# Opening maxima of two cross attentions: the last third of the scores folded in on TensorE and ScalarE

## Chip, cores and metric

One Trainium2 chip. The program runs on 8 cores, each with its own 2 of 16 batches; no core exchanges data with another. The metric is the device time of one execution, in microseconds, of the slowest core.

## The reference, cut to what matters

A decoder: self attention, cross attention to a context of 1,500 keys of 64 channels, feed-forward, a mixture of 8 experts (top 2), a second cross attention to the same context, and a second mixture (top 1). Per batch there are 56 query rows of 128 channels and 16 heads. The two cross attentions are the parts that the change touches:

```python
a = softmax(einsum('bshd,bthd->bhst', q, k) * D ** (-0.5))          # over t = 1500 keys
o = einsum('bhst,bthd->bhsd', a, v)
```

The softmax subtracts the largest score of each row (a query of a head) before the exponential. In the kernel each cross attention has 2 x 16 x 56 = 1,792 such rows of 1,500 scores in all, and the largest score of a row is found by computing the row's scores once with the queries down the partitions and reducing them.

## The kernel before, in words

The kernel is written out engine by engine: each of the five engines has a list of instructions in one fixed order, and semaphores tie them together. What an engine does next is settled by its list, so a wait holds up everything behind it on the same engine.

**CrossAttention** (instances `xa0` and `xa1`) works in four units, w = 0 to 3, each one batch and eight heads (448 query columns). A unit has three steps of four key tiles (125 keys each). For each tile TensorE makes the scores with keys down the partitions (`pe_scores`), ScalarE exponentiates them (L798), and one step later TensorE multiplies by the values (`pe_values`, L1042 in xa0, L1244 in xa1). Before a unit starts, the negated maximum of each row must stand as an extra operand row, so that the matmul of the scores subtracts it. The maxima of unit w + 1 are made beside unit w: `pe_max` (L690) writes 500 scores of a block of query rows to one of three PSUM banks, and VectorE reduces them (L833, `dve_max`). `pe_max` number n waits until reduction n - 3 is done (`mx_read`). Which tile carries one of them is in `MAX_AT`; for xa0's first unit the slots are (1,1,0,1), (1,0,1,1), (1,1,0,1), after three ahead of the first tile.

**The opening.** The maxima of unit 0 have nothing to hide behind. `pe_first_max(n)` (L656) writes all three 500-wide thirds of a block to three banks (`FIRST_BANKS` 0 and 3: banks 0 to 2 or 3 to 5), and `dve_first_max(n)` (L822) reduces 1,500 columns at once. There are four blocks (128 rows in xa0, 112 in xa1), two sets of banks. When the fourth is reduced, TensorE transposes the 4 columns of maxima (L705, `pe_max_rows`) and ScalarE writes them negated into the operand in four instructions (L783, `act_max_rows`), for which the first tile waits (`row_done`).

In xa0 the queries are made in four chunks (`pe_queries` L970; ScalarE copies L985; VectorE's low part L993; GpSimd copies L1000, `pool_queries`), between the first maxima. Keys are in `YH` (high part) and `YLM` (low part). In xa1 queries and keys are `Q` and `KS`.

**Background** (`bg`) prepares keys and values in 18 jobs in one order, `kkkkyyykkyyyvvvvvv`: k makes xa1's keys (TensorE L517, ScalarE L538), y turns the context for xa0 (TensorE L528, ScalarE writes YH at L544, VectorE writes YLM at L553), v makes xa1's values (TensorE L521, ScalarE L542). Jobs have PSUM banks in `BANKS`; a job waits until the previous job of its bank has been read, by ScalarE (`high_done`) and, for y, by VectorE too (`low_done`). In the cross attention, `jobs_at` lists places (step, tile, before or after the values) at which one job is issued. TensorE and ScalarE take the next job of the whole list there. VectorE takes part only in y jobs, and takes the next y job:

```python
def take(self, engine, n):
    at = self.at[engine]
    self.at[engine] = at + n
    return [(k, *job) for k, job in enumerate(self.jobs)
            if engine != "dve" or job[0] == "y"][at:at + n]
```

At each tile VectorE's list has the maxima of that tile's slot first and the background's y half last. Before the change jobs k4 and k5 are issued by TensorE between the third and fourth first reduction, and `jobs_at` of xa0 is ((0, 2, 0), (1, 1, 0), (1, 1, 1)): y3, y4, y5. Once y5 is written, `pe_max` 9 and later (unit 2 is the other batch) may start.

`keep_clock` (L116) issues dummy matmuls that keep TensorE's clock up where it would idle.

Of the kernel before, what the change touches and what calls it, by code (L numbers as in the profile page):

```python
# [458 lines left out]
class Background:  # L459
# [7 lines left out]

    BANKS = {"k": (1, 6, 0, 1, 0, 1), "y": (1, 0, 4, 2, 2, 2), "v": (3, 5, 3, 7, 7, 7)}
    ORDER = "kkkkyyykkyyyvvvvvv"
# [146 lines left out]
class CrossAttention:  # L616
# [16 lines left out]
    ROW_BANK, SPREAD_AT = 2, 128  # L633
    FIRST_BANKS = (0, 3)

    def __init__(self, K, name, scale, layer, bg, jobs_at=()):
        self.K, self.scale, self.layer, self.bg, self.jobs_at = K, scale, layer, bg, jobs_at
        s = lambda x: K.sem(f"{name}_{x}")
        self.mx_mm, self.mx_read = s("max_scores_done"), s("max_scores_read")
        self.first_mm, self.first_max = s("first_max_scores_done"), s("first_max_done")  # L640
        self.mx_done, self.mt_done, self.row_done = s("max_done"), s("max_transposed"), s("max_rows_done")
        self.sc_done, self.exp_done = s("scores_done"), s("exp_done")
        self.pv_done, self.zb_done = s("values_done"), s("z_spread_done")
        self.u_done = s("unit_done")


    def pe_first_max(self, pe, n):

        nc, K, b = self.K.nc, self.K, self.layer.FIRST_BLOCKS[n]
        for r in self.layer.max_ready(0, b):  # L650
            pe.wait_ge(*r)
        if n >= 2:
            pe.wait_ge(self.first_max, n - 1)
        for k in range(NKC):
            rows, keys = self.layer.max_operands(0, b, k)
            last = nc.tensor.matmul(K.ps[0:self.layer.BLOCK, self.FIRST_BANKS[n % 2] + k, 0:KC], rows, keys, start=True, stop=True)  # L656
        last.then_inc(self.first_mm, 1)

# [158 lines left out]
    def dve_first_max(self, dve, n):  # L817
        nc, K, b = self.K.nc, self.K, self.layer.FIRST_BLOCKS[n]
        dve.wait_ge(self.first_mm, n + 1)
        bank = self.FIRST_BANKS[n % 2]  # L820
        rows = slice(0, self.layer.BLOCK)
        nc.vector.tensor_reduce(K.xa_MX[rows, b:b + 1], K.ps[rows, bank:bank + NKC, 0:KC], axis=AX.XY,  # L822
                                op=ALU.max).then_inc(self.first_max, 1)

    def dve_max(self, dve, n):
        nc, K = self.K.nc, self.K
        w, i = self.max_of(n)
        rows = slice(0, self.layer.BLOCK)
# [50 lines left out]
class FoldedLayer:  # L879
# [227 lines left out]
class StackedLayer:  # L1107
# [19 lines left out]
    def __init__(self, K, wq, wq_loaded, bq, neg_low, own_row, xT, x_ready, oT, keys_ready):  # L1127
# [291 lines left out]
def build(nc, d, out, K):  # L1419
# [37 lines left out]
    flat = lambda t: t.rearrange(f"p {' '.join('abcd'[:len(t.shape) - 1])} -> p ({' '.join('abcd'[:len(t.shape) - 1])})")  # L1457
    K.hT = Arena(flat(exps)).take(2, NF, T)
    queries = Arena(flat(K.U))
# [55 lines left out]
                      oT[:, :, :], m_done, [(ylm_filled, 1), (qm_cleared, 1)], (bg.high_done, n_y), (bg.low_done, bg.lows[n_y]),  # L1515
                      [(bg.mm_done, bg.after("y", NKC)), (bg.mm_done, bg.after("y", 2 * NKC))])
    xa0 = CrossAttention(K, "xa0", 32 ** -0.5, xl0, bg, ((0, 2, 0), (1, 1, 0), (1, 1, 1)))
    xa0_out = Project(K, XO[:, :], [x], row("a2_li1_b"), [(xl0.vbias[:, c:c + 1].broadcast_to([128, T]), chunks(A2[1])[:, c, :]) for c in range(4)]
# [21 lines left out]
    with nc.Block() as block:  # L1540
# [43 lines left out]
        def _(pool):  # L1584
# [46 lines left out]
        def _(pe):  # L1631
# [150 lines left out]
        def _(dve):  # L1782
# [155 lines left out]
```

## Time and profile before

| | us |
|---|---|
| median of 3 runs | 202.95 (202.88 to 204.18) |
| the profiled execution | 203.32 |
| span of its slowest core | 201.5 |
| spans of the eight cores | 199.9 to 201.5 |
| PE busy in the span | 189.1 (94%) |
| ScalarE (ACT) busy | 114.9 (57%) |
| VectorE (DVE) busy | 108.2 (54%) |
| GpSimd (POOL) busy | 54.6 (27%) |

The time of an execution is the span of the slowest core and 1.8 us around it. PE is TensorE's matmuls and PEld its weight loads. TensorE's granted clock is 1.000 on every core. A busy share is an average over the whole span; what bounds a stage is read from that stage's rows.

### The profile page before, as it was taken

The page shows a single profiled execution, that of the slowest core. Times are in us where ns is not written, and L with a number is a line of the kernel's source. Part 1 is how long each engine was busy: PE and PEld are TensorE (multiplying, and loading weights), DVE is VectorE, ACT ScalarE, POOL GpSimd, SP SyncE. Part 2 cuts the span into 40 slices and gives each one's busy share as a digit, 9 for nine tenths or more (in the row PEclk, how much of TensorE's full clock was granted, in tenths as well). Part 3 has the DMA queues.
Part 4 walks back from the last instruction along what each step waited for, and adds up shares of the span by engine and source line. Part 5 has one row for each costly group of instructions (what it writes and reads, how often), then busy time and mean ns, then how long its engine had stood idle before and what let it go on. Part 6 is the DMA issues. An engine that isn't in the chain of part 4 may idle for free.

```text
span 201.5 us, 4265 instructions; the slowest of 8 cores (199.9 to 201.5 us)
## 1 busy us (share of the span) xinstructions
PE 189.1 (94%) x1701; PEld 144.7 (72%) x1701; DVE 108.2 (54%) x240; ACT 114.9 (57%) x280; POOL 54.6 (27%) x58
## 2 busy tenths in 40 slices
PE   8889899989899999999998899989999998989995
PEld 8866657747575665645488899878678786769994
DVE  5267678896563765501044362369798884123421
ACT  2238598337774576555344664532877768852662
POOL 5605646620089993000011300142000000103000
PEclk9999999999999999999999999999999999999999
DMA  6999960000000599981993000299300000000000
GB/s 104 265 270 300 279 226 3 2 0 3 0 0 2 115 193 226 207 177 54 361 286 137 0 5 0 80 335 289 134 3 0 3 3 2 3 0 3 0 0 11
DMA packets 3602, 20.58 MB, mean 102 GB/s; under 512 B 545, under 2 KB 1045, under 8 KB 2431
## 3 DMA queue, kind: packets, MB, share of 16 engines
q1 hardware_dynamic: 3583, 20.32, 36.7%
q8 instruction: 13, 0.21, 0.5%
q14 instruction: 6, 0.05, 0.1%
HBM read 15.65 MB, written 0.06 MB: 78 GB/s over the span
## 4 chain that ended last, share of the span: by engine, by line
PE 70%; DVE 11%; DMA 7%; ACT 3%; issue 3%; POOL 2%; SPq 2%; DVEq 0%
PE ps L1042 10%; DMA arena<-in_ctx 7%; PE ps L690 7%; PE ps L1330 7%; PE ps L1321 7%; PE ps L1035 6%; PE ps L1036 5%; PE ps L1244 5%; PE ps L1230 4%; PE ps L116 3%; DVE xa_MX L822 2%; DVE xa_MP L833 2%; PE ps L521 2%; PE ps L528 2%; PE ps L656 1%
## 5 line engine op out<-in xcount | busy, mean ns | idle before, releaser
L798 ACT ACTIVATE arena<-ps 125x448 f32<-125x448 f32 x96 | 48.1, 545 | 20.8 <-PE ps L1036 12.8
L833 DVE TENSOR_REDUCE xa_MP<-ps 112x1 f32<-112x500 f32 (+1 forms) x66 | 41.2, 674 | 15.1 <-PE ps L690 14.6
L1357 ACT ACTIVATE arena<-ps,consts 128x112 f32<-128x112 f32 x64 | 17.2, 359 | 11.9 <-PE ps L1330 11.9
L116 PE MATMUL ps<-minus_half 128*128 128x128 f32 x142 | 20.7, 295 | 0.9 <-POOL euler L1586 0.9
L184 POOL TENSOR_TENSOR ln_rstd<-ln_var,minus_half 112x1 f32<-112x1 f32 x9 | 5.1, 570 | 59.1 <-DVE ln_var L168 59.1
L116 PEld LDWEIGHTS ps<-minus_half 128*128 128x128 f32 x142 | 19.4, 210 | 2.2 <-issue 1.1
L1042 PE MATMUL ps<-arena,ytw 125*64 125x448 f32 x96 | 20.6, 551 | 0.0
L1230 PE MATMUL ps<-Q,KS 128*125 128x224 f32 x96 | 18.3, 285 | 0.8 <-ACT arena L798 0.4
L1230 PEld LDWEIGHTS ps<-Q,KS 128*125 128x125 f32 x96 | 15.6, 186 | 4.7 <-issue 1.8
L1035 PE MATMUL ps<-Q,YH 128*125 128x448 f32 x48 | 18.9, 394 | 0.0
L1036 PE MATMUL ps<-QM,YLM 128*125 128x448 f32 x48 | 17.5, 364 | 0.0
L1330 PE MATMUL ps<-xnT,W 128*128 128x112 f32 x128 | 16.8, 277 | 0.0
L1321 PE MATMUL ps<-W,arena 128*112 128x128 f32 x128 | 16.3, 273 | 0.0
L1330 PEld LDWEIGHTS ps<-xnT,W 128*128 128x128 f32 x128 | 15.4, 192 | 0.3
L690 PE MATMUL ps<-KS,Q 128*112 128x500 f32 x36 | 14.7, 416 | 0.4 <-ACT V L542 0.4
L1321 PEld LDWEIGHTS ps<-W,arena 128*112 128x112 f32 x128 | 14.8, 177 | 0.0
L1035 PEld LDWEIGHTS ps<-Q,YH 128*125 128x125 f32 x48 | 8.9, 185 | 7.1 <-issue 5.3
L822 DVE TENSOR_REDUCE xa_MX<-ps 128x1 f32<-128x1500 f32 (+1 forms) x8 | 13.3, 1707 | 0.7 <-PE ps L656 0.7
L1410 DVE SCALAR_TENSOR_TENSOR X<-ps,gate,X 112x128 f32<-112x128 f32 x16 | 5.6, 351 | 14.6 <-PE ps L1321 14.3
L1244 PE MATMUL ps<-arena,V 125*32 125x112 f32 x384 | 11.9, 262 | 0.3 <-ACT arena L798 0.3
L1042 PEld LDWEIGHTS ps<-arena,ytw 125*64 125x64 f32 x96 | 5.8, 136 | 8.4 <-issue 4.9
L690 PE MATMUL ps<-YH,Q 128*128 128x500 f32 x30 | 11.8, 403 | 0.0
(175 smaller groups left out, 294.7 us busy)
## 6 DMA issues: line engine op xcount, KB each, us to landing
W<-in_w SPq DMA_DIRECT2D x4, 2048.0 KB
KS<-W SPq DMA_DIRECT2D x12, 375.0 KB, 6.9
V<-in_fold SPq DMA_DIRECT2D x1, 1280.0 KB, 17.3
arena<-in_a SPq DMA_DIRECT2D x2, 512.0 KB, 12.1
arena<-in_a SPq DMA_DIRECT2D x1, 1024.0 KB, 6.8
arena<-in_a SPq DMA_DIRECT2D x3, 256.0 KB, 7.7
arena<-in_ctxT SPq DMA_DIRECT2D x1, 750.0 KB, 10.5
arena<-in_ctx SPq DMA_DIRECT2D x1, 672.0 KB
```

Source lines behind the costliest of these rows:

```text
L116: self.nc.tensor.matmul(self.ps[:, bank, 0:128], some, some, start=True, stop=True, skip_group_check=True)
L690: nc.tensor.matmul(K.ps[0:self.layer.BLOCK, self.MAX_BANKS[n % len(self.MAX_BANKS)], 0:KC], rows, keys, start=True, stop=True).then_inc(se ...
L798: nc.scalar.activation(K.PT[:, st % 2, i, :], K.ps[0:TT, self.SCORE_BANKS[n % len(self.SCORE_BANKS)], 0:UC], ACT.Exp, scale=self.scale).th ...
L822: nc.vector.tensor_reduce(K.xa_MX[rows, b:b + 1], K.ps[rows, bank:bank + NKC, 0:KC], axis=AX.XY, op=ALU.max).then_inc(self.first_max, 1)
L833: nc.vector.tensor_reduce(K.xa_MP[rows, i:i + 1], K.ps[rows, self.MAX_BANKS[n % len(self.MAX_BANKS)], 0:KC], axis=AX.X, op=ALU.max).then_i ...
L1035: nc.tensor.matmul(out, K.YH[:, keys], K.Q[:, cols], start=True, stop=False)
L1036: return nc.tensor.matmul(out, K.YLM[:, keys], K.QM[:, cols], start=False, stop=True)
L1042: last = nc.tensor.matmul(bank[64 * j:64 * j + 64, 0:UC], self.K.ytw[:, NTT * u + t + j, :], pt[:, j, :], start=t == 0, stop=t == NTT - 2, ...
L1230: last = nc.tensor.matmul(out[:, self.GC * g:self.GC * g + self.GC], K.KS[:, 2 * G + g, KEYS * u + TT * t:KEYS * u + TT * t + TT], K.Q[:, ...
L1244: last = nc.tensor.matmul(bank[32 * q:32 * q + 32, 0:cols], self.K.v1[:, VW * (n + q):VW * (n + q) + 32], pt[:, j, cols * q:cols * q + col ...
L1321: last = nc.tensor.matmul(ps[0:T, bank, 0:CH], K.hT[:, e % 2, f, :], self.W2[:, e, f, :], start=f == 0, stop=f == NF - 1)
L1330: last = nc.tensor.matmul(ps[:, self.H_BANKS[e % 2], T * f:T * f + T], self.W1[:, e, 128 * f:128 * f + 128], self.xT, start=True, stop=Tru ...
```

## The change

In the opening of both cross attentions the maximum of three thirds a, b, c of a block's scores is taken over two: max(a, b, c) = max(a, b + relu(c - b)). TensorE writes a and b to two banks, and c - b to a third, in one matmul against keys that GpSimd has subtracted beforehand (`pool_apart`); ScalarE writes relu(c - b) to SBUF (`act_first`); TensorE adds it to b's bank by a matmul with an identity (`pe_first_add`); VectorE reduces 1,000 columns. In xa1 VectorE, no longer ScalarE, writes the four rows of maxima, in one instruction (`dve_max_rows`). In xa0 jobs k4 and k5 leave the opening and are issued inside the first unit, on bank 2 with y3 to y5, and `jobs_at` becomes five places; in the opening of xa1 the three v jobs stand at other places and dummy matmuls are fewer.

```diff
-    BANKS = {"k": (1, 6, 0, 1, 0, 1), "y": (1, 0, 4, 2, 2, 2), "v": (3, 5, 3, 7, 7, 7)}
+    BANKS = {"k": (1, 6, 0, 1, 2, 2), "y": (1, 0, 4, 2, 2, 2), "v": (3, 5, 3, 0, 5, 3)}
...
     def pe_first_max(self, pe, n):
...
+        nc, K, layer, b = self.K.nc, self.K, self.layer, self.layer.FIRST_BLOCKS[n]
+        banks, apart, rows = layer.FIRST_BANKS[n % len(layer.FIRST_BANKS)], layer.APART_BANKS[n % 2], slice(0, layer.BLOCK)
+        for r in layer.max_ready(0, b):
             pe.wait_ge(*r)
+        if n >= len(layer.FIRST_BANKS):
+            pe.wait_ge(self.first_max, n - len(layer.FIRST_BANKS) + 1)
         if n >= 2:
-            pe.wait_ge(self.first_max, n - 1)
-        for k in range(NKC):
-            rows, keys = self.layer.max_operands(0, b, k)
-            last = nc.tensor.matmul(K.ps[0:self.layer.BLOCK, self.FIRST_BANKS[n % 2] + k, 0:KC], rows, keys, start=True, stop=True)
-        last.then_inc(self.first_mm, 1)
+            pe.wait_ge(self.first_relu, n - 1)
+        for k in range(2):
+            query, keys = layer.max_operands(0, b, k)
+            nc.tensor.matmul(K.ps[rows, banks + k, 0:KC], query, keys, start=True, stop=k == 0, skip_group_check=True)
+        pe.wait_ge(*layer.apart_ready)
+        nc.tensor.matmul(K.ps[rows, apart, 0:KC], query, layer.keys_apart(b), start=True, stop=True, skip_group_check=True
+                         ).then_inc(self.first_mm, 1)
+
+    def pe_first_add(self, pe, n):
+        K, layer = self.K, self.layer
+        banks, rows = layer.FIRST_BANKS[n % len(layer.FIRST_BANKS)], slice(0, layer.BLOCK)
+        pe.wait_ge(K.one_ready, 1)
+        pe.wait_ge(self.first_relu, n + 1)
+        K.nc.tensor.matmul(K.ps[rows, banks + 1, 0:KC], K.one[rows, rows], K.larger[rows, n % 2, :], start=False, stop=True,
+                           skip_group_check=True).then_inc(self.first_sum, 1)
+
+    def act_first(self, act, n):
+        K, rows = self.K, slice(0, self.layer.BLOCK)
+        act.wait_ge(self.first_mm, n + 1)
+        if n >= 2:
+            act.wait_ge(self.first_sum, n - 1)
+        K.nc.scalar.activation(K.larger[rows, n % 2, :], K.ps[rows, self.layer.APART_BANKS[n % 2], 0:KC], ACT.Relu
+                               ).then_inc(self.first_relu, 1)
...
     def dve_first_max(self, dve, n):
...
-        nc.vector.tensor_reduce(K.xa_MX[rows, b:b + 1], K.ps[rows, bank:bank + NKC, 0:KC], axis=AX.XY,
+        nc.vector.tensor_reduce(K.xa_MX[rows, b:b + 1], K.ps[rows, bank:bank + 2, 0:KC], axis=AX.XY,
...
+    def dve_max_rows(self, dve):
+        nc, K = self.K.nc, self.K
+        n, rows = len(self.layer.BLOCKS[0]), self.layer.BLOCK
+        dve.wait_ge(self.mt_done, 1)
+        nc.vector.tensor_tensor(self.layer.rows_tile()[0:n, 0:n * rows].rearrange("p (b c) -> p b c", b=n),
+                                over(K.ps[0:n, self.ROW_BANK, 0:rows], n), along(K.minus_block[0:n, 0:n], rows),
+                                ALU.mult).then_inc(self.row_done, n)
...
+    FIRST_BANKS, APART_BANKS = (0, 3), (2, 5)
...
+    def pool_apart(self, pool):
+        keys = self.K.YH
+        pool.wait_ge(*self.first_keys)
+        self.K.nc.gpsimd.tensor_tensor(self.K.apart[:, 0, :], keys[:, 2 * KC:3 * KC].bitcast(F32), keys[:, KC:2 * KC].bitcast(F32),
+                                       ALU.subtract).then_inc(self.apart_done, 1)
...
+    FIRST_BANKS, APART_BANKS = (0, 2, 4), (7, 6)
...
-    xa0 = CrossAttention(K, "xa0", 32 ** -0.5, xl0, bg, ((0, 2, 0), (1, 1, 0), (1, 1, 1)))
+    xa0 = CrossAttention(K, "xa0", 32 ** -0.5, xl0, bg, ((0, 0, 0), (0, 2, 0), (1, 0, 0), (1, 1, 1), (1, 3, 0)))
...
             xl0.pool_queries(pool, range(2))
+            xl0.pool_apart(pool)
             bg.pool_scale(pool)
...
             moe0.pool(pool)
+            xl1.pool_apart(pool)
             ln_x3.pool(pool)
...
             xa0.pe_first_max(pe, 0)
             xa0.pe_first_max(pe, 1)
-
+            xa0.pe_first_add(pe, 0)
             xl0.pe_queries(pe, 2)
-            pe.wait_ge(xl0.ql_done, 2 * NB)
+            xa0.pe_first_add(pe, 1)
             xa0.pe_first_max(pe, 2)
+            xa0.pe_first_add(pe, 2)
+            xa0.pe_first_max(pe, 3)
+            xa0.pe_first_add(pe, 3)
             xl0.pe_queries(pe, 3)
-            xa0.pe_first_max(pe, 3)
-
-            pe.wait_ge(xa0.first_max, 3)
-            bg.pe(pe, 2)
             xa0.pe_max_rows(pe, 0)
             xl0.pe_aside(pe)
 
-            pe.wait_ge(bg.high_done, n_first + 2)
             xa0.pe(pe)
...
             moe0.pe(pe)
+            bg.pe(pe, 1)
             xl1.pe_bias(pe)
-            K.keep_clock(1, 5)
             ln_x3.pe(pe)
+            K.keep_clock(1, 2)
+            xl1.pe_queries(pe)
+            bg.pe(pe, 1)
             K.keep_clock(1, 3)
-            xl1.pe_queries(pe)
-            K.keep_clock(1, 5)
 
             xa1.pe_first_max(pe, 0)
+            pe.wait_ge(xl1.qs_done, NB)
             xa1.pe_first_max(pe, 1)
+            xa1.pe_first_add(pe, 0)
+            pe.wait_ge(bg.high_done, len(bg.jobs) - 1)
+            xa1.pe_first_max(pe, 2)
+            xa1.pe_first_add(pe, 1)
+            xa1.pe_first_max(pe, 3)
+            xa1.pe_first_add(pe, 2)
+            xa1.pe_first_add(pe, 3)
+
+            pe.wait_ge(xa1.first_max, 2)
             bg.pe(pe, 1)
-
-            pe.wait_ge(xl1.qs_done, NB)
-            K.keep_clock(xl1.Q_BANK, 4)
-            xa1.pe_first_max(pe, 2)
-            bg.pe(pe, 1)
-            xa1.pe_first_max(pe, 3)
-            K.keep_clock(xl1.Q_BANK, 5)
-
-            pe.wait_ge(xa1.first_max, 3)
-            bg.pe(pe, 1)
+            K.keep_clock(7, 1)
             xa1.pe_max_rows(pe, 0)
 
             pe.wait_ge(bg.high_done, len(bg.jobs))
...
+            nc.scalar.copy(K.one, K.ident).then_inc(K.one_ready, 1)
             ln_xy.act(act)
...
             xl0.act_queries(act, 1)
+            xa0.act_first(act, 0)
+            xa0.act_first(act, 1)
             xl0.act_queries(act, 2)
+            xa0.act_first(act, 2)
+            xa0.act_first(act, 3)
             xl0.act_queries(act, 3)
-            bg.act(act, 2)
             xa0.act_max_rows(act, 0)
...
             load_table(ACT.Exp)
+            bg.act(act, 1)
             ln_x3.act(act)
             xl1.act_queries(act)
-            bg.act(act, 3)
-            xa1.act_max_rows(act, 0)
+            bg.act(act, 1)
+            for n in range(NBLK):
+                xa1.act_first(act, n)
+            bg.act(act, 1)
             xa1.act(act)
...
                 xa1.dve_first_max(dve, b)
+            xa1.dve_max_rows(dve)
             xa1_out.dve_base(o)
```

The first `FIRST_BANKS` line is xa0's, the second xa1's. VectorE's own list in xa0's opening (reduce 0, 1, low part of chunk 2, reduce 2, 3, the rest) is as it was, and `CrossAttention.dve` and `Background.take` are unchanged.

## Rows read from the trace of the kernel before

**Rows 1.** Busy time by stretch of the span: PE, PEld, DVE, ACT, POOL, granted clock

```profile
42.00:45.00 3.00, 2.32 (x7) 0.76 (x5) 3.00 (x4) 0.73 (x2) 0.68 (x3) 1.00 0.00 0
...
60.00:70.00 10.00, 10.00 (x62) 5.51 (x59) 5.67 (x9) 4.87 (x11) 9.92 (x4) 1.00 0.19 40
...
90.00:102.00 12.00, 12.00 (x109) 6.42 (x110) 1.25 (x2) 6.16 (x13) 0.00 (x0) 1.00 0.64 205
```

**Rows 2.** Timeline of xa0's opening: start, length, engine, line, what, count

```profile
36.13 1.52 POOL L1000 CAST QM<-Q 64x224 fp32r<-64x224 f32 x4 [0.99 <-ACT Q L985]
...
36.81 1.75 PE L656 MATMUL ps<-YH,Q 128*128 128x500 f32 x6 [0.30 <-DVE Q L993]
...
37.73 1.47 POOL L612 TENSOR_TENSOR ytw<-arena,bg_stat 125x768 f32<-125x768 f32 x1
37.78 3.33 DVE L822 TENSOR_REDUCE xa_MX<-ps 128x1 f32<-128x1500 f32 x2
...
38.40 1.04 PE L970 MATMUL ps<-xnT,W 128*128 128x112 f32 x8
...
41.33 3.33 DVE L822 TENSOR_REDUCE xa_MX<-ps 128x1 f32<-128x1500 f32 x2
...
43.09 1.94 PE L517 MATMUL ps<-arena 128*128 128x500 f32 x4 [0.68 <-DVE xa_MX L822]
...
44.87 0.27 PE L705 MATMUL ps<-consts,xa_MX 128*4 128x128 f32 x1
...
45.65 1.09 ACT L783 ACTIVATE QM<-ps,consts 4x128 fp32r<-4x128 f32 x4
...
46.83 0.43 PE L1035 MATMUL ps<-Q,YH 128*125 128x448 f32 x1
```

**Rows 3.** Groups of instructions by line and shape: busy us, mean ns, idle before

```profile
L833 DVE TENSOR_REDUCE xa_MP<-ps 128x1 f32<-128x500 f32 x30 | 19.1, 676 | 11.1 <-PE ps L690 10.9
...
L822 DVE TENSOR_REDUCE xa_MX<-ps 128x1 f32<-128x1500 f32 x4 | 6.7, 1702 | 0.0
L566 POOL TENSOR_TENSOR W<-W 128x3000 fp32r<-128x3000 f32 x1 | 6.6, 6618 | 0.1
...
L553 DVE SCALAR_TENSOR_TENSOR YLM<-ps,consts,YH 64x500 fp32r<-64x500 f32 x6 | 4.4, 744 | 4.7 <-ACT YH L544 4.6
L538 ACT ACTIVATE W<-ps,consts 128x500 f32<-128x500 f32 x6 | 3.9, 690 | 2.3 <-PE ps L517 2.3
L542 ACT COPY V<-ps 125x512 f32<-125x512 f32 x6 | 3.6, 593 | 10.5 <-PE ps L521 10.5
...
L955 POOL TENSOR_TENSOR arena<-arena 128x512 f32<-128x512 f32 x1 | 1.3, 1294 | 0.1
```

**Rows 4.** Timeline of xa0's first unit, y5's wait and the step's values

```profile
54.98 1.07 PE L528 MATMUL ps<-consts,ytw 125*64 125x125 f32 x16 [0.74 <-issue]
...
59.66 1.72 PE L1042 MATMUL ps<-arena,ytw 125*64 125x448 f32 x8
```

**Rows 5.** Timeline of xa1's opening

```profile
133.43 1.58 PE L656 MATMUL ps<-KS,Q 128*112 128x500 f32 x6 [0.75 <-DVE Q L1179]
...
134.37 6.60 DVE L822 TENSOR_REDUCE xa_MX<-ps 112x1 f32<-112x1500 f32 x4 [0.73 <-PE ps L656]
...
141.02 0.26 PE L705 MATMUL ps<-consts,xa_MX 112*4 112x112 f32 x1
141.03 0.59 ACT L542 COPY V<-ps 125x512 f32<-125x512 f32 x1 [2.08 <-PE ps L521]
141.52 1.05 ACT L783 ACTIVATE Q<-ps,consts 4x112 fp32r<-4x112 f32 x4
...
142.20 5.36 DVE L833 TENSOR_REDUCE xa_MP<-ps 112x1 f32<-112x500 f32 x9 [1.03 <-PE ps L690]
142.62 0.48 PE L1230 MATMUL ps<-Q,KS 128*125 128x224 f32 x2
```

**Rows 6.** Timeline of the start, ScalarE's first work after its constants

```profile
7.82 0.45 ACT L199 ACTIVATE xnT<-ps,consts 128x112 f32<-128x112 f32 x1 [3.28 <-PE ps L190]
```

More of the change, by code:

```diff
@@ L633 @@
     ROW_BANK, SPREAD_AT = 2, 128
-    FIRST_BANKS = (0, 3)
     def __init__(self, K, name, scale, layer, bg, jobs_at=()):
@@ L640, in __init__ @@
         self.first_mm, self.first_max = s("first_max_scores_done"), s("first_max_done")
+        self.first_relu, self.first_sum = s("first_relu_done"), s("first_sum_done")
         self.mx_done, self.mt_done, self.row_done = s("max_done"), s("max_transposed"), s("max_rows_done")
@@ L647, in pe_first_max @@
     def pe_first_max(self, pe, n):
-        nc, K, b = self.K.nc, self.K, self.layer.FIRST_BLOCKS[n]
-        for r in self.layer.max_ready(0, b):
+        nc, K, layer, b = self.K.nc, self.K, self.layer, self.layer.FIRST_BLOCKS[n]
+        banks, apart, rows = layer.FIRST_BANKS[n % len(layer.FIRST_BANKS)], layer.APART_BANKS[n % 2], slice(0, layer.BLOCK)
+        for r in layer.max_ready(0, b):
             pe.wait_ge(*r)
+        if n >= len(layer.FIRST_BANKS):
+            pe.wait_ge(self.first_max, n - len(layer.FIRST_BANKS) + 1)
         if n >= 2:
-            pe.wait_ge(self.first_max, n - 1)
-        for k in range(NKC):
-            rows, keys = self.layer.max_operands(0, b, k)
-            last = nc.tensor.matmul(K.ps[0:self.layer.BLOCK, self.FIRST_BANKS[n % 2] + k, 0:KC], rows, keys, start=True, stop=True)
-        last.then_inc(self.first_mm, 1)
+            pe.wait_ge(self.first_relu, n - 1)
[19 more added lines that the diff above has]
+                               ).then_inc(self.first_relu, 1)
     def max_count(self, w):
@@ L818, in dve_first_max @@
         nc, K, b = self.K.nc, self.K, self.layer.FIRST_BLOCKS[n]
-        dve.wait_ge(self.first_mm, n + 1)
-        bank = self.FIRST_BANKS[n % 2]
-        rows = slice(0, self.layer.BLOCK)
-        nc.vector.tensor_reduce(K.xa_MX[rows, b:b + 1], K.ps[rows, bank:bank + NKC, 0:KC], axis=AX.XY,
+        dve.wait_ge(self.first_sum, n + 1)
+        bank, rows = self.layer.FIRST_BANKS[n % len(self.layer.FIRST_BANKS)], slice(0, self.layer.BLOCK)
+        nc.vector.tensor_reduce(K.xa_MX[rows, b:b + 1], K.ps[rows, bank:bank + 2, 0:KC], axis=AX.XY,
                                 op=ALU.max).then_inc(self.first_max, 1)
@@ L901, in __init__ @@
     def __init__(self, K, WQT, WKM, w_loaded, xT, x_ready, wv, wv_last, wv_loaded, lny_g, lny_g_last, lny_b, oT, m_done, filled,
-                 high_ready, low_ready, turned):
-        self.wv_last, self.lny_g_last, self.turned = wv_last, lny_g_last, turned
+                 high_ready, low_ready, turned, first_keys):
+        self.wv_last, self.lny_g_last, self.turned, self.first_keys = wv_last, lny_g_last, turned, first_keys
         self.filled, self.high_ready, self.low_ready = filled, high_ready, low_ready
@@ L914, in __init__ @@
         self.vbias = K.sb("xa0_vbias", [128, 4])
+        self.apart_done = s("xa0_keys_apart")
+        self.apart_ready = (self.apart_done, 1)
     def pe_fold(self, pe, chunks):
@@ L1030, in rows_tile, with keys_apart @@
         return self.K.QM
+    def pool_apart(self, pool):
[3 more added lines that the diff above has]
+                                       ALU.subtract).then_inc(self.apart_done, 1)
+    def keys_apart(self, b):
+        return self.K.apart[:, 0, :]
     def pe_scores(self, out, w, t):
@@ L1133, in __init__ @@
         self.finished, self.own_done, self.recip_done = s("xa1_finished"), s("xa1_own_done"), s("xa1_recip_done")
+        self.apart_done = s("xa1_keys_apart")
+        self.apart_ready = (self.apart_done, 2)
     def pe_bias(self, pe):
@@ L1225, in rows_tile, with pool_apart, keys_apart @@
         return self.K.Q
+    def pool_apart(self, pool):
+        for r in self.keys_ready:
+            pool.wait_ge(*r)
+        for g in range(2):
+            keys = self.K.KS[:, g, :]
+            self.K.nc.gpsimd.tensor_tensor(self.K.apart[:, g, :], keys[:, 2 * KC:3 * KC].bitcast(F32),
+                                           keys[:, KC:2 * KC].bitcast(F32), ALU.subtract).then_inc(self.apart_done, 1)
+    def keys_apart(self, b):
+        return self.K.apart[:, b // 2, :]
     def pe_scores(self, out, w, t):
@@ L1457, in build @@
     flat = lambda t: t.rearrange(f"p {' '.join('abcd'[:len(t.shape) - 1])} -> p ({' '.join('abcd'[:len(t.shape) - 1])})")
-    K.hT = Arena(flat(exps)).take(2, NF, T)
+    K.hT, K.larger = Arena(flat(exps)).take(2, NF, T), sb("larger", [128, 2, KC], F32R)[:, :, :]
+    K.apart, K.one, K.one_ready = sb("apart", [128, 2, KC], F32R)[:, :, :], sb("one", [128, 128], F32R)[:, :], K.sem("one_ready")
     queries = Arena(flat(K.U))
@@ L1515, in build @@
                       oT[:, :, :], m_done, [(ylm_filled, 1), (qm_cleared, 1)], (bg.high_done, n_y), (bg.low_done, bg.lows[n_y]),
-                      [(bg.mm_done, bg.after("y", NKC)), (bg.mm_done, bg.after("y", 2 * NKC))])
-    xa0 = CrossAttention(K, "xa0", 32 ** -0.5, xl0, bg, ((0, 2, 0), (1, 1, 0), (1, 1, 1)))
+                      [(bg.mm_done, bg.after("y", NKC)), (bg.mm_done, bg.after("y", 2 * NKC))], (bg.high_done, n_first))
+    xa0 = CrossAttention(K, "xa0", 32 ** -0.5, xl0, bg, ((0, 0, 0), (0, 2, 0), (1, 0, 0), (1, 1, 1), (1, 3, 0)))
     xa0_out = Project(K, XO[:, :], [x], row("a2_li1_b"), [(xl0.vbias[:, c:c + 1].broadcast_to([128, T]), chunks(A2[1])[:, c, :]) for c in range(4)]
```

## The prediction

> **What bounds the kernel now.** I read the cores first: all run at a granted clock of 1.000, so no core is special. Then the stretches of the span: between 60 and 102 us TensorE is busy in every microsecond while VectorE and ScalarE have room [rows 1]. So a delay handed to TensorE at 60 us in xa0 is not given back later in that layer. The two openings are different. In the timeline of xa0's opening VectorE reduces 1,500 columns twice in 3.33 us, puts in one short operation, and does it twice again [rows 2]; in xa1's opening four reductions stand in one unbroken row of 6.60 us [rows 5]. TensorE idles or does background work beside them. There the reduction sets the pace, and it is what the change shortens. The sum is made against the profiled execution, 203.32 us (span 201.5 and 1.8 around it); its difference is then put on the median, 202.95.
>
> **Prices.** A reduction of 500 columns lasts 0.676 us, one of 1,500 lasts 1.702 [rows 3]: 1.03 ns a column, so 1,000 columns last 1.19; back to back they start 6.60 / 4 = 1.65 apart now and, 0.52 less, 1.13 apart after. A relu of 500 columns lies between the copy of 512 (0.593) and the 500 with a bias column (0.690) [rows 3]; it has no such column but writes SBUF for TensorE: I take 0.65. A matmul of 500 columns follows the one before by about 0.22 and its result stands 0.4 after its start: in [rows 2] six with a short wait among them take 1.75. From one engine's end to the next one's start I take 0.05, as between 141.52 + 1.05 and the first score at 142.62 [rows 5]. GpSimd's subtraction of 500 columns lies between 6.618 x 500 / 3000 = 1.10 and 1.29 (512 columns) [rows 3]; taken 1.2.
>
> **xa0, the opening.** Each block gets a new chain: the c - b matmul, relu, the add, and only then the reduction, 0.4 + 0.05 + 0.65 + 0.05 + 0.4 + 0.05 = 1.6 us. The first block pays it in full, and something else first: c - b needs the subtracted keys, and `pool_apart` stands in GpSimd's list behind the four copies that end at 36.13 + 1.52 = 37.65 [rows 2]. So the keys are there at about 38.95 and not at the 37.2 at which TensorE could use them. TensorE waits in order, and the second block's matmuls stand behind that wait. Then: third matmul of block 0 at 39.0 to 39.4, relu to 40.1, add at 40.15 to 40.55, reduction 0 at 40.6, where the trace has it at 37.78 [rows 2]. Reduction 1 follows at 41.7, its add done. Block 2 can't start before reduction 0 frees its banks (41.8): its c - b is done at 42.65, relu at 43.35, add at 43.8, reduction 2 at 43.85 to 45.05 (VectorE's low part of chunk 2 fits ahead of it). Block 3's first matmul stands behind that add: c - b at 44.45, relu to 45.15, add to 45.6, reduction 3 at 45.65 to 46.85. The transpose is at 46.9; it was at 44.87 [rows 2]. So four reductions save 2.1 us and the chain, twice exposed, with GpSimd's lateness costs 4.1. ScalarE then writes the rows after its copies of chunk 3 (end 47.1), until 48.2. VectorE's last low parts end at 47.8, `pe_aside` at 48.1, three `pe_max` at 48.75, so the first tile starts at about 48.8 for 46.83 [rows 2]: **+1.95**. ScalarE's delay by job k5 in the old opening is gone, but the queue behind chunk 3 takes its place.
>
> **xa0, the first unit.** Jobs k4 and k5 cost TensorE 1.94 us together [rows 2]. At their old place they lay while VectorE reduced and cost nearly nothing; now they stand between tiles, each 0.97 of TensorE's list, 0.69 of ScalarE's: **+1.94**. A third edit isn't visible in the text of the diff. VectorE takes the next y job at each place of `jobs_at`, and the first two places are now k jobs. So its y3 half stands after tile (0,0), y4's after (0,2), y5's after (1,0), while TensorE issues y3, y4, y5 at (1,0), (1,1), (1,3). VectorE therefore waits at y3 and at y4 with maxima already in PSUM queued behind. No circle closes: `pe_max` 6, the last before y3, needs four reductions, and four are done. Counting from TensorE's end t of y4: YH by ScalarE at t + 0.83, YLM (0.744 [rows 3]) to 1.6, reduction 5 to 2.25. `pe_max` 8 wants exactly that reduction and TensorE would reach it at t + 1.05: 1.2 us of wait. y5 behind it ends at 3.5, its YH at 4.35; `pe_max` 9 waits for this, 0.45. VectorE's y5 half to 5.1, reduction 7 to 5.75: `pe_max` 10 waits 0.8. Together 2.45. In the old unit y5 waited 0.74 for y4's low half [rows 4], with smaller waits some 1.3 in all, from the same count of the stretch: 12 tiles of 0.42, 8 maxima of 0.21, 3 y jobs of 1.0, values 1.65 and a transpose 0.2 are 11.6 of the 12.8 from 46.83 to 59.66 [rows 2, 4]. Waits of 2.45 for 1.3: **+1.15**. The values that start at 59.66 start at about 64.7, 5.0 later, in front of the stretch where TensorE never idles. GpSimd's split and the loads behind it move by the same amount as their user.
>
> **xa1.** `pool_apart` (twice 1.2) stands in GpSimd's list behind the gate of the mixture, long ahead. The v jobs fill what dummy matmuls filled. The c - b of block 0 stands at 134.27, for the first reduction at 134.37 [rows 5]; relu to 134.95, add to 135.4, reduction 0 at 135.45, 1.1 later. Three pairs of banks and no query work between let the chain run under the reductions: 1 at 136.6, 2 at 137.8, 3 at 138.9 to 140.1. The transpose is at 140.1 for 141.02. VectorE's one instruction of 448 columns takes between 0.3 and 0.74 (the 500-column instruction with three operands [rows 3]); taken 0.6, as its columns are nearer to the latter. With the base addition behind, the first `dve_max` starts at 141.3 for 142.20, the first score at 141.1 for 142.62 [rows 5]. From there VectorE's reductions, in one row of nine [rows 5], set the pace of the first unit: **-0.9**, and -1.5 if the scores did.
>
> **At no cost.** The copy of the identity lies in ScalarE's 3.28 us of idling ahead of 7.82 [rows 6]; uncovered it would be 0.25. v3 ahead of the bias (0.9) lies in the wait for the layer norm that five dummies filled.
>
> **A rule beside the relu.** In the rows of both openings ScalarE changes between copies and scaled or biased activations with no table load among them [rows 2, 5]. The Trainium skill, "ScalarE: Activation LUTs", section "Table sets: the hidden batching unit", says that cheap functions, relu by name, are in every set; by it the relus bring no load, and no row here has a relu.
>
> **The sum.** +1.95 + 1.94 + 1.15 - 0.9 = +4.15: 207.5 in terms of the profiled execution, 207.1 against the median.
>
> **Rivals.**
> A, the late halves don't bite: the waits in the first unit fall where TensorE waited anyway, nothing is added to the old 1.3 us, and these still hide part of the k jobs, up to all of the 1.3. Then 1.95 + 1.94 - 0.9 = +3.0, 205.9, down to 204.6. For it: I modelled a queue whose waits overlap. Against it: `pe_max` 8 needs reduction 5, which stands behind y4's half whatever else happens.
> B, faster or level: the chain hides in xa0 as in xa1. It needs the subtracted keys by 37.2, that is GpSimd's copies shorter than seen, and relus ahead of the reductions. Reduction 0 would then start at 38.8 and the four end at 43.6, 1.0 ahead of now: -1.0 + 0.64 (k jobs less the 1.3) - 0.9 = -1.3, 201.7. Without the hiding of k jobs it is 202.95. Against it: GpSimd's list ends its copies at 37.65 [rows 2], and there are only two sets of banks.
> C, TensorE's clock falls. In xa0's opening it would stand idle about 1.6 us at 37.4 and 0.7 us twice more, 3.7 of 10 us; the thinnest stretch of the trace there is 2.32 busy of 3, at a clock of 1.00 [rows 1]. Half speed on 7 serial matmuls (0.2 each) and on three us of issue behind them costs 3: 210. No row has the lower level. The Trainium skill, "TensorE: Matmul & The Clock Gate", section "HAM oscillation — how this bites in real kernels", holds that gaps of idling bring the half rate back; that is this rival, and shorter gaps at full clock in the trace speak against it so far.
> D, a relu loads a table after all: 1.3 to 2.6 us in each opening, about 211.
>
> **How the numbers follow.** Forecast 0.60, own range 206.1 to 208.3 (relu and subtraction between their bounds move it by 0.3, the waits by 0.7, the rows in xa1 by 0.6). A 0.18, B 0.12 (half of it faster by over 1%), C 0.08, D 0.02. The range of 8 in 10 takes the forecast's and A's: 204.4 to 208.8. Two us, 1%, is about what a measurement of this kernel can tell from no change. Below 200.9 lies 0.06; within 1% of 202.95 the rest of B and A's low end, 0.10; above 205.0 0.84.
>
> **What would show it.** Right: TensorE's first c - b matmul waits for GpSimd's subtraction until about 39; first reduction in xa0 near 40.6, transpose near 46.9, first tile near 48.8; VectorE waits at y3 and y4 (`YLM` by ScalarE) ahead of reductions whose matmuls are long done, and TensorE waits for VectorE at `pe_max` 8 and 10; values of the second step near 64.7; xa1's opening 0.9 shorter. Wrong: if reduction 0 of xa0 starts before 39.5, B; if waits for reductions in xa0's first unit are under 1 us in all, A; a granted clock under 1.00 between 38 and 60, C; a table load beside the relus, D.

## The result and the profile after

The changed kernel takes 212.09 us (median of 6, 210.36 to 212.95) where the kernel before takes 203.01: a ratio of 1.043, interval 1.040 to 1.046. The forecast was 207.1 with a range of 204.4 to 208.8. The direction was right, the time lies outside the range. The profiled execution took 210.36 us, its slowest core a span of 208.6. In some executions, of the kernel before too, the cores of one die run at a lower clock and the time is about a tenth longer; every time given here leaves those out.

The view of the cores shows at once that this profile isn't one program at one speed. Span and mean granted clock by core, after:

```profile
core 0: 208.6 us, clock 0.984
core 1: 208.3 us, clock 0.992
core 2: 206.3 us, clock 1.000
core 3: 206.2 us, clock 1.000
core 4: 208.5 us, clock 0.984
core 5: 206.7 us, clock 0.992
```

A mean of 0.984 is some 6.7 us at half speed, the shortfall of 0.016 in 208.6 us doubled. Core 0's busy time in stretches of 2 us (PE, PEld, DVE, ACT, POOL, granted clock; the counterpart of [rows 1]) shows where:

```profile
36.00:38.00 2.00, 0.69 (x2) 0.30 (x2) 1.02 (x4) 0.53 (x2) 1.79 (x4) 1.00 0.00 0
38.00:40.00 2.00, 1.58 (x5) 1.12 (x6) 0.00 (x0) 0.59 (x1) 1.80 (x2) 0.76 0.00 0
40.00:42.00 2.00, 2.00 (x10) 1.92 (x10) 1.20 (x1) 0.59 (x1) 0.00 (x0) 0.50 0.00 0
...
44.00:46.00 2.00, 1.21 (x5) 0.80 (x5) 1.29 (x2) 0.59 (x1) 0.00 (x0) 1.00 0.01 4
46.00:48.00 2.00, 1.58 (x11) 1.26 (x11) 1.54 (x3) 0.59 (x2) 0.27 (x1) 1.00 0.00 0
48.00:50.00 2.00, 2.00 (x12) 1.78 (x13) 1.42 (x4) 1.11 (x4) 0.60 (x3) 0.82 0.00 0
50.00:52.00 2.00, 2.00 (x6) 1.33 (x5) 1.87 (x4) 0.60 (x2) 0.00 (x0) 0.50 0.00 0
52.00:54.00 2.00, 2.00 (x8) 1.35 (x7) 0.06 (x1) 1.05 (x3) 0.00 (x0) 0.83 0.00 0
```

TensorE is busy for 0.69 of the 2 us from 36, then the clock falls to 0.50, the lower of its two levels (1.2 of 2.4 GHz). It comes back, TensorE has waits again from 44 to 48 (1.21 and 1.58 of 2), and it falls a second time, at 49, just as the dense first unit begins. Read the last three rows with care: PE is "busy" all the time, because its matmuls take twice as long. In each fall the clock is low for 3.4 us (at 0.50 of full speed a row at 0.82 has 0.7 us of it, one at 0.83 the same: 0.7 + 2 + 0.7). In this execution five cores fell in the opening (0, 4, 5, 6 and 7) and four as the first unit began (0, 1, 4 and 7).

So a core at full clock is what the sum of the prediction speaks of. Core 3 is one. Its timeline of xa0's opening, to be laid beside [rows 2] (core 3 of the kernel before issued the first maxima at 36.11, so times compare directly with that core, and with [rows 2] after adding 0.7):

```profile
36.13 0.69 PE L662 MATMUL ps<-YH,Q 128*128 128x500 f32 x2 [0.30 <-DVE Q L1029]
...
37.05 1.23 POOL L1071 TENSOR_TENSOR apart<-YH 128x500 fp32r<-128x500 f32 x1
...
38.34 0.49 PE L664 MATMUL ps<-apart,Q 128*128 128x500 f32 x1 [1.51 <-POOL apart L1071]
...
40.11 2.32 DVE L845 TENSOR_REDUCE xa_MX<-ps 128x1 f32<-128x1000 f32 x2 [2.94 <-PE ps L672]
...
43.10 0.47 PE L672 MATMUL ps<-larger,one 128*128 128x500 f32 x1 [0.77 <-ACT larger L680]
...
43.60 1.20 DVE L845 TENSOR_REDUCE xa_MX<-ps 128x1 f32<-128x1000 f32 x1 [0.89 <-PE ps L672]
...
45.52 1.20 DVE L845 TENSOR_REDUCE xa_MX<-ps 128x1 f32<-128x1000 f32 x1 [0.72 <-PE ps L672]
...
46.78 0.27 PE L729 MATMUL ps<-consts,xa_MX 128*4 128x128 f32 x1 [0.41 <-DVE xa_MX L845]
...
48.75 0.37 PE L1080 MATMUL ps<-Q,YH 128*125 128x448 f32 x1
```

GpSimd's subtraction ends at 38.28 and TensorE waited 1.51 us for it. The brackets behind the reductions, 2.94, 0.89 and 0.72 us, are VectorE idle until an add is done. On core 3 of the kernel before the transpose stood at 44.17 and the first tile at 46.13.

```profile
44.17 0.27 PE L705 MATMUL ps<-consts,xa_MX 128*4 128x128 f32 x1
...
46.13 0.43 PE L1035 MATMUL ps<-Q,YH 128*125 128x448 f32 x1
...
58.95 1.72 PE L1042 MATMUL ps<-arena,ytw 125*64 125x448 f32 x8
```

The first unit on core 3 of the changed kernel, where [rows 4] has y5's wait:

```profile
55.46 0.74 DVE L553 SCALAR_TENSOR_TENSOR YLM<-ps,consts,YH 64x500 fp32r<-64x500 f32 x1 [4.53 <-ACT YH L544]
56.24 0.68 DVE L856 TENSOR_REDUCE xa_MP<-ps 128x1 f32<-128x500 f32 x1
...
58.58 0.74 DVE L553 SCALAR_TENSOR_TENSOR YLM<-ps,consts,YH 64x500 fp32r<-64x500 f32 x1 [1.66 <-ACT YH L544]
59.35 1.26 DVE L856 TENSOR_REDUCE xa_MP<-ps 128x1 f32<-128x500 f32 x2
60.08 0.49 PE L714 MATMUL ps<-YH,Q 128*128 128x500 f32 x1 [1.02 <-DVE xa_MP L856]
...
63.85 0.50 PE L714 MATMUL ps<-YH,Q 128*128 128x500 f32 x1 [0.57 <-DVE xa_MP L856]
...
65.19 1.72 PE L1087 MATMUL ps<-arena,ytw 125*64 125x448 f32 x8
```

VectorE sits idle 4.53 us for y3's YH while a reduction's matmul is long done, and 1.66 for y4's; then TensorE waits 1.02 and 0.57 for VectorE at `pe_max` 8 and 10. The values start at 65.19 for 58.95, 6.24 later.

xa1's opening on core 3, for [rows 5]:

```profile
138.89 0.69 PE L662 MATMUL ps<-KS,Q 128*112 128x500 f32 x2 [0.32 <-DVE Q L1227]
...
141.05 2.31 DVE L845 TENSOR_REDUCE xa_MX<-ps 112x1 f32<-112x1000 f32 x2 [1.96 <-PE ps L672]
...
143.52 2.31 DVE L845 TENSOR_REDUCE xa_MX<-ps 112x1 f32<-112x1000 f32 x2 [0.16 <-PE ps L672]
...
145.88 0.26 PE L729 MATMUL ps<-consts,xa_MX 112*4 112x112 f32 x1 [0.31 <-DVE xa_MX L845]
146.25 0.61 DVE L867 TENSOR_TENSOR Q<-ps,consts 4x448 fp32r<-4x448 f32 x1 [0.42 <-PE ps L729]
...
146.98 5.34 DVE L856 TENSOR_REDUCE xa_MP<-ps 112x1 f32<-112x500 f32 x9
```

From the first maxima to the first reduction of the next unit there are 8.09 us here (138.89 to 146.98) and 8.77 in [rows 5] (133.43 to 142.20): 0.68 gained. Of these, 0.60 stand ahead of the transpose (6.99 us from the first maxima for 7.59), where the reductions are shorter and the v jobs stand elsewhere; the single instruction for the rows of maxima gives VectorE little, as its own first reduction waits behind it.

The prices, by line and shape (for [rows 3]):

```profile
L845 DVE TENSOR_REDUCE xa_MX<-ps 128x1 f32<-128x1000 f32 x4 | 4.8, 1200 | 5.3 <-PE ps L672 5.3
...
L680 ACT ACTIVATE larger<-ps 128x500 fp32r<-128x500 f32 x4 | 2.3, 587 | 4.8 <-PE ps L664 4.8
```

### The profile page after: what moved, and what is told of

The parts are those of the page before. It is cut to its first block, busy times and chain, and to the rows that moved or that the text cites. A ratio compares the mean times of both kernels' runs of the same rounds, so it can differ in the third digit from the quotient of the medians.

```text
span 208.6 us, 4241 instructions; the slowest of 8 cores (206.2 to 208.6 us)
## 1 busy us (share of the span) xinstructions
PE 191.9 (92%) x1677; PEld 144.6 (69%) x1677; DVE 106.5 (51%) x241; ACT 118.3 (57%) x285; POOL 58.2 (28%) x61
## 4 chain that ended last, share of the span: by engine, by line
PE 74%; DVE 13%; ACT 4%; issue 4%; POOL 3%; DMA 1%; DVEq 0%
PE ps L1087 10%; PE ps L1389 7%; PE ps L714 7%; PE ps L1380 7%; PE ps L1080 5%; PE ps L1303 5%; PE ps L1081 4%; PE ps L1289 4%; DVE xa_MP L856 3%; PE ps L116 2%; PE ps L517 2%; PE ps L528 2%; PE ps L662 2%; PE ps L241 2%; DVE xa_MX L845 2%
## 5 line engine op out<-in xcount | busy, mean ns | idle before, releaser
L1080 PE MATMUL ps<-Q,YH 128*125 128x448 f32 x48 | 20.3, 422 | 0.0
L116 PE MATMUL ps<-minus_half 128*128 128x128 f32 x110 | 16.7, 301 | 0.9 <-POOL euler L1646 0.9
L116 PEld LDWEIGHTS ps<-minus_half 128*128 128x128 f32 x110 | 15.5, 216 | 1.4 <-POOL euler L1646 0.9
L714 PE MATMUL ps<-YH,Q 128*128 128x500 f32 x30 | 12.5, 430 | 1.8 <-DVE xa_MP L856 1.6
L845 DVE TENSOR_REDUCE xa_MX<-ps 128x1 f32<-128x1000 f32 (+1 forms) x8 | 9.4, 1198 | 7.4 <-PE ps L672 7.4
```

The source lines that it names most:

```text
L116: self.nc.tensor.matmul(self.ps[:, bank, 0:128], some, some, start=True, stop=True, skip_group_check=True)
L714: nc.tensor.matmul(K.ps[0:self.layer.BLOCK, self.MAX_BANKS[n % len(self.MAX_BANKS)], 0:KC], rows, keys, start=True, stop=True).then_inc(se ...
L1080: nc.tensor.matmul(out, K.YH[:, keys], K.Q[:, cols], start=True, stop=False)
```

## The experiments

All times are medians; the kernel before took 202.9 to 203.0 beside each. The theory after the result was: 5.4 us of waits and work that a core at full clock shows, and some 4 us of a clock that falls. The first four kernels take it apart.

**Dummies in xa0's opening.**

```diff
         for k in range(2):
             ...
+        if some:
+            K.keep_clock(apart, some)
         pe.wait_ge(*layer.apart_ready)
...
-            xa0.pe_first_max(pe, 0)
+            xa0.pe_first_max(pe, 0, 6)
...
             xa0.pe_first_max(pe, 2)
+            K.keep_clock(5, 3)
             xa0.pe_first_add(pe, 2)
             xa0.pe_first_max(pe, 3)
+            K.keep_clock(2, 3)
             xa0.pe_first_add(pe, 3)
             xl0.pe_queries(pe, 3)
+            K.keep_clock(5, 2)
```

> The changed kernel with dummy matmuls in xa0's opening alone: 6 while TensorE waits for GpSimd's subtraction, 3 and 3 at the waits for the third and fourth relu, 2 ahead of the transpose; nothing else moves. My theory after the result: the 9 us of the change are 5.4 us of waits and added work that a core at full clock shows (span 206.2 where the kernel before had 201.5, from a start 0.7 us earlier) and some 4 us of a TensorE clock that falls in xa0's opening on most cores. It expects a granted clock of 1.00 on all eight cores, spans near 206.3, 208.1 us. Rival: the clock is only a sign, and the cores differ for another reason (the cores of a die getting in each other's way): it expects 211 to 212 as before, whatever the clock says, or a clock still under 1.00 in the first unit, where the matmuls are real ones.

Measured 208.35 us (208.30 to 208.60), ratio 1.027 (1.025 to 1.028), and every core at full clock:

```profile
core 0: 206.6 us, clock 1.000
...
core 3: 206.2 us, clock 1.000
```

Fourteen dummies that compute nothing take 3.7 us off (212.09 to 208.35; 3.3 if the two ratios are compared). The rival is out. The dummies cost nothing themselves: core 3 is at 206.2 with and without them, and from its first maxima to the values of the second step it takes 29.06 us in both. What is left, 208.35 - 202.95 = 5.4 us, is the edit proper.

**VectorE's y halves in place**, on top of the dummies.

```diff
-        return [(k, *job) for k, job in enumerate(self.jobs) if engine != "dve" or job[0] == "y"][at:at + n]
+        return [(k, *job) for k, job in list(enumerate(self.jobs))[at:at + n] if engine != "dve" or job[0] == "y"]
...
-            bg.dve(dve, NKC)
+            bg.dve(dve, n_first)
```

> The kernel with the dummies, and VectorE's y halves taken from the whole list of jobs, so that each stands at the tile at which TensorE issues its job (y3 at (1,0), y4 at (1,1), y5 at (1,3)) and not one or two places early. My theory: TensorE's waits in xa0's first unit fall by 1.2 us, from 2.6 to about 1.4; 1.2 us under the kernel with dummies, 206.9. Rival A of the prediction, the late halves don't bite: no difference over 0.3 us, 208.1.

206.44 us, ratio 1.018 (1.014 to 1.022): 1.9 us less, more than the 1.2 expected. On core 3 the first tile starts at 49.07 and the second step's values at 63.59, 14.52 us for 16.46 with the dummies and the halves out of place (48.79 to 65.25).

```profile
49.07 0.37 PE L1082 MATMUL ps<-Q,YH 128*125 128x448 f32 x1
...
63.59 1.72 PE L1089 MATMUL ps<-arena,ytw 125*64 125x448 f32 x8
```

Rival A is out: the halves bite, and harder than forecast.

**GpSimd's subtraction ahead of its query copies**, dummies at the relus only.

```diff
-            xl0.pool_queries(pool, range(2))
             xl0.pool_apart(pool)
+            pool.wait_ge(xl0.apart_done, 1)
+            xl0.pool_queries(pool, range(2))
```

> The kernel with dummies at the relus only, and GpSimd subtracts the keys ahead of its four query copies (it waits for its end before the first copy). My theory: the subtracted keys are there at 35.8 us for 38.3, TensorE never waits for them, reduction 0 starts near 38.6 for 40.1, and everything behind moves by 1.5: 206.6. Rival: the first chain is held by something else that comes nearly as late (VectorE's low parts of the queries, ScalarE's copies): under 0.5 us, 207.8.

206.56 us (206.51 to 206.64), 1.8 less than with the dummies; reduction 0 at 38.60 as expected:

```profile
38.60 2.32 DVE L845 TENSOR_REDUCE xa_MX<-ps 128x1 f32<-128x1000 f32 x2 [1.14 <-PE ps L672]
```

**xa1's part alone**: the changed kernel with xa0's opening, banks and job places of before (its diff to the kernel before is the xa1 half of the change).

> The kernel before with the change in xa1 alone: xa0's opening, job places and banks of k4 and k5 as before. My theory: from the first maxima of xa1 to its first reduction of unit 1 8.1 us stand for 8.8, a clock of 1.00, 0.7 us under the kernel before: 202.3. Rival: the fewer dummies let the clock fall, or the moved v jobs push the layer norm: 203.0 or more.

202.32 us in 10 executions, ratio 0.9975 (0.9961 to 0.9988), and 202.1 in a later set, ratio 0.9954 (0.994 to 0.997), all cores at 1.00. xa1's half is a gain of 0.6 to 0.9 us.

**Which waits bring the clock down?** Two kernels with one half of the dummies each.

> The changed kernel with the six dummies at GpSimd's subtraction alone, none at the relus. On the profiled core of the changed kernel the clock is at its lower level twice, around 38.6 to 43 and around 49 to 52.7 us. My theory: it falls for idling ahead of each; the first fall goes with these dummies, the second, behind the waits of 43 to 47.7, stays on some cores: between the two kernels, about 210. Rival: the one wait of 1.5 us for GpSimd is the whole cause, the shorter waits at the relus harm nothing: a clock of 1.00 on all cores and 208.3.

> The changed kernel with the eight dummies at the relus and ahead of the transpose alone, none at GpSimd's subtraction. My theory, the counterpart of the run before: the first fall stays on some cores, the second goes: about 210, clocks under 1.00 between 38 and 43 us only. Rival: the relus' waits are the whole cause: 208.3 with a clock of 1.00; if the wait for GpSimd alone is it, 211 to 212.

With dummies only at GpSimd's subtraction: 211.33 us, ratio 1.042. In the profiled execution seven cores ran at 0.999 or more with spans of 205.8 to 206.2, one fell, once, and late:

```profile
44.00:48.00 4.00, 2.82 (x19) 2.11 (x17) 3.28 (x6) 1.80 (x6) 0.84 (x3) 0.98 0.00 0
48.00:52.00 4.00, 4.00 (x12) 3.06 (x11) 2.63 (x5) 1.08 (x4) 0.03 (x1) 0.50 0.02 4
52.00:56.00 4.00, 4.00 (x12) 2.77 (x11) 0.09 (x1) 2.02 (x4) 0.00 (x0) 0.67 0.00 0
```

That is one fall, but the clock is low for 6.8 us, twice as long as in either fall shown above. The price is best read from a core's own first maxima to its values of the second step, since the cores don't start together:

```profile
36.44 0.69 PE L662 MATMUL ps<-YH,Q 128*128 128x500 f32 x2 [0.30 <-DVE Q L1031]
...
68.48 1.72 PE L1089 MATMUL ps<-arena,ytw 125*64 125x448 f32 x8
```

That is 32.04 us, and 29.05 on core 0 of the same execution (35.99 to 65.04): the fall costs 3.0 us. One core of eight is enough for the metric. With dummies only at the relus: 209.73 us (208.81 to 210.15), ratio 1.031. There six cores fell, all between 37.9 and 44 us, none later. Core 1 of that execution:

```profile
40.00:44.00 4.00, 4.00 (x16) 3.44 (x17) 1.38 (x2) 1.60 (x4) 1.14 (x1) 0.62 0.00 0
44.00:48.00 4.00, 3.80 (x25) 3.25 (x24) 2.84 (x4) 1.35 (x3) 0.69 (x2) 1.00 0.01 2
```

Both waits do it, neither alone explains the whole. On the six cores that fell, first maxima to values take 29.79 to 30.20 us, on the two that didn't 29.05: the early fall costs 0.7 to 1.2. (The spans mislead here. The two longest, 208.3, belong to cores that began the first maxima at 37.4 and 37.6 us, the others at 35.3 to 36.6.) The late fall costs more: 1.5 us on core 1 of the changed kernel, where it was the only one (36.73 to 67.25), 3.0 here where it lasted twice as long; both together cost 2.1 to 2.3 on cores 0, 4 and 7 there. The place of the falls was as expected. The first of the two times is 1.3 us over the "about 210" of the expectation: one long fall on one core sets it.

**k4 and k5 in the waits.** The dummies at the relus are replaced by real work.

```diff
-    BANKS = {"k": (1, 6, 0, 1, 2, 2), ...
+    BANKS = {"k": (1, 6, 0, 1, 5, 2), ...
...
-    ... bg, ((0, 0, 0), (0, 2, 0), (1, 0, 0), (1, 1, 1), (1, 3, 0)))
+    ... bg, ((0, 2, 0), (1, 1, 0), (1, 1, 1)))
...
             xa0.pe_first_max(pe, 2)
+            bg.pe(pe, 1)
             xa0.pe_first_add(pe, 2)
-            xa0.pe_first_max(pe, 3)
+            xa0.pe_first_max(pe, 3, (bg.high_done, n_first + 1))
+            bg.pe(pe, 1)
             xa0.pe_first_add(pe, 3)
             xl0.pe_queries(pe, 3)
+            K.keep_clock(5, 2)
+            pe.wait_ge(bg.high_done, n_first + 2)
```

> The subtraction ahead of the query copies, and jobs k4 and k5 in the opening again, each in the place of the dummies at a relu (banks 5 and 2); the places in the first unit as in the kernel before, so only y jobs stand there and VectorE's halves are in place by themselves. My theory: the two jobs cost TensorE nearly nothing where it waits for a relu, and 1.9 us between tiles; the rest of xa0's opening is 0.8 later than in the kernel before, xa1 gains 0.65: 203.1 (202.8 to 203.7), a clock of 1.00. Rival: the moved k jobs cost little in the first unit either, its waits being what they are: then this is no better than the run with both repairs and the jobs between the tiles.

> The kernel with dummies at the relus, the subtraction first and VectorE's y halves in place, k4 and k5 still between the tiles. My theory: the two repairs add up, 1.8 and 1.9 off 208.35: 204.7. Rival: both feed the same wait, and what one gives the other can't: 206 or more.

The kernel with both repairs and the jobs between the tiles takes 204.7 us, ratio 1.008: the repairs add up. The kernel with the jobs in the waits takes 203.28 (202.91 to 203.75), ratio 1.002: 1.4 less again, and a clock of 0.999 or more without a dummy at the relus (two stay ahead of the transpose). Its first unit on core 3:

```profile
47.58 0.36 PE L1082 MATMUL ps<-Q,YH 128*125 128x448 f32 x1
...
60.38 1.72 PE L1089 MATMUL ps<-arena,ytw 125*64 125x448 f32 x8
```

These are 12.80 us, as in the kernel before (12.82), where the kernel with both repairs has 14.52 (47.15 to 61.67). So the k jobs cost the unit 1.72 us between the tiles; in the opening they make the first tile 0.3 to 0.4 later. The y jobs moved back to their old places in the same edit, and what they give by themselves was not measured.

**A plain first block.** What remains of xa0's loss, 203.3 for 202.3 with xa0 untouched, should be the first block's bare chain. On top of the kernel with the jobs in the waits:

```diff
+        plain = n < layer.PLAIN
...
-        for k in range(2):
+        for k in range(3 if plain else 2):
...
-            xa0.pe_first_add(pe, 0)
...
-            xa0.act_first(act, 0)
```

> The kernel with the jobs in the waits, and xa0's first block reduced over all 1,500 columns as in the kernel before; blocks 1 to 3 folded. My theory: what is left of xa0's loss is the chain of the first block, which nothing covers; a plain first block starts VectorE 1.25 us earlier and costs 0.5 more there, and covers the second block's chain. Block 2 may start 0.65 earlier, and the following steps move with it: 202.7, 0.6 under the run with both in place. Rival: the loop of relu, add and reused banks behind block 2 sets the end whatever the first block does: 203.2.

> The kernel before with the change in xa1 alone once more, on the same chip as the kernel with a plain first block in xa0: 202.3; it stays 0.4 ahead of that if my theory of the chain holds.

202.59 us (12 executions), ratio 0.999 (0.9965 to 1.0014): 0.7 less (0.6 by the ratios), as expected; the two intervals just overlap, so the size is rough. VectorE starts early and the second block's chain lies under its first reduction, all but 0.35 us:

```profile
37.18 1.70 DVE L852 TENSOR_REDUCE xa_MX<-ps 128x1 f32<-128x1500 f32 x1
...
39.24 1.20 DVE L852 TENSOR_REDUCE xa_MX<-ps 128x1 f32<-128x1000 f32 x1 [0.35 <-PE ps L678]
...
43.39 1.20 DVE L852 TENSOR_REDUCE xa_MX<-ps 128x1 f32<-128x1000 f32 x1 [0.96 <-PE ps L678]
```

It is still not ahead of xa1's part alone on the same chip (202.1), with 0.4 us between them. That one, with xa0 left as it was, is the version to keep: 0.25 to 0.5% faster than the kernel before, 4.7% less than the changed one.

## Why the prediction was wrong, and where it was right

The step that failed is in "How the numbers follow": **rival C, the falling clock, given a chance of 0.08 and left out of the range.** The prediction had the mechanism and the idling that sets it off (at 37.4 and twice more). That its price is close (3 us; the dummies give 3.7) is partly luck: it priced one fall in the opening, which measures 0.7 to 1.2 us, and not the second one, on the dense first unit, nor that the slowest of eight cores counts. It argued C away with "shorter gaps at full clock in the trace speak against it so far". It had worked out 3.7 idle us of 10 beside a thinnest old stretch of 2.32 busy in 3, that is, more waiting than any row of before has, and still took the rows of before for a sign of safety. (Core 3 of the changed kernel idles 3.5 of the 10 us from 36.) In the six executions of the changed kernel 40 of 48 cores show a mean clock of 0.992 or less, and none of the six had all eight at full clock. Forecast and C are one event here, not two: the forecast's waits are what lets the clock fall. With the clock held the kernel takes 208.35 us, inside the range, but 1.3 above the forecast.

The other terms, on cores at full clock:

- **Opening of xa0, +1.95**: +2.62 on core 3 (first tile at 48.75 for 46.13). The shape was right to the step: GpSimd's lateness, 1.51 us of TensorE waiting; block 2 held by its banks; block 3 behind block 2's add. GpSimd took 1.26 (1.2 forecast), the relu 0.587 (0.65), the reduction 1.200 (1.19). The excess lies in the hand-overs: the add started 0.14 after a relu's end and a matmul after a wait lasted 0.47, where I had 0.05 and 0.4. Against the forecast's times (after adding 0.7) reduction 0 is 0.2 us late, reduction 2 0.45, reduction 3 and the transpose 0.6. Swapping GpSimd's order brought reduction 0 forward by 1.51 and returned 1.8; the other 0.3 was not followed.
- **First unit, +1.94 and +1.15**: together +3.62 (16.44 for 12.82 us from first tile to the values). Putting the y halves back gave 1.9, not the 1.15 forecast; the k jobs cost the unit 1.7, not 1.94, and moving them into the waits gave 1.4 net. The mismatch between VectorE's list and `jobs_at` was read rightly from unchanged code; its size was taken too small. By the prediction's own count of the work in that stretch (13.5 us) the waits were 2.9 us, not 2.45, and with the halves in place 1.0, less than the old 1.3, as y5 no longer finds its bank taken.
- **xa1, -0.9**: -0.68 in the trace, -0.6 to -0.9 in the times of the kernel with xa1's part alone. The one-instruction rows took 0.614 (0.6).
- **No table load** stands beside any relu (the program has six, before and after), as the Trainium skill, "ScalarE: Activation LUTs", section "Table sets: the hidden batching unit", has it; the trace agrees, with relus of 0.587 us between copies. Rival D is out.
- **Rival A** is out by the y halves' 1.9 us, **rival B** by reduction 0: it starts at 40.11, 40.8 on the times of [rows 2], after VectorE was idle 2.94 us.

The 5.4 us that are left with the clock held, against 4.15 forecast, divide into y halves 1.9, GpSimd's order 1.8, the k jobs 1.4, what remains of xa0 1.0, and xa1 -0.65; 3.7 of clock on top make 9.1. These are steps along one chain of kernels, so they sum to the total by construction. What was tested is that the two repairs add up. Of the 1.0, a plain first block gives back 0.6 to 0.7; the rest was not taken apart.

## What to carry to other kernels

An edit that takes work off the bounding engine by passing it through two others adds their latency at every place where the bounding engine has nothing else to do. In xa0 that was three times (2.94, 0.89 and 0.72 us of VectorE idling); in xa1 the first block's chain stood bare too (1.96), but the others lay under reductions already running (0.16), and the fold paid. Fold only blocks of the latter kind. That xa1's third pair of banks makes this difference is argued from the waits; no run gave xa0 a third pair or took it from xa1. Where an edit makes TensorE wait in short pieces, count a fall of the clock on the slowest of all cores as part of the forecast, and fill the waits with background jobs before trusting any sum. When a shared schedule is consumed by several engines with a filter of their own, moving an entry of another kind shifts the filtered engine's work too, although its code is untouched.

## What the runs showed of the hardware that was not expected

Waits of at most 1.54 us, with a TensorE that is busy in between, bring the granted clock down to 0.50, for 3.4 us at a time in the changed kernel and 6.8 in the one with dummies at the subtraction alone; with the waits filled no core falls. Which of eight identical cores falls differs from execution to execution: in the profiled one cores 2 and 3 stayed at 1.00 throughout with the same waits (1.51 and 1.52 us for GpSimd, as on the cores that fell). The Trainium skill, "TensorE: Matmul & The Clock Gate", section "A second HAM failure mode: psum-queue depth-cycling", describes a clock that swings when TensorE idles briefly and often between groups of matmuls; the traces agree, with six of eight cores under 1.00. The price depends on what the fall lands on: 0.7 to 1.2 us in the latency-bound opening, 1.5 on the dense unit behind for a clock that is low equally long, 3.0 for one low twice as long.
